# Criss-cross attention on eight cores: the own projection in two parts round the transposes, and the Wv load and high-part copies at other places

### What is the reference?

```python
q = einsum('oc,bchw->bohw', Wq, x) + bq      # B=4, C=512, H=W=128, C//8 = 64 rows of q and k
k = einsum('oc,bchw->bohw', Wk, x) + bk
v = einsum('oc,bchw->bohw', Wv, x) + bv
energy_H = einsum('bchw,bciw->bhwi', q, k)   # column attention, the diagonal masked to -inf
energy_W = einsum('bchw,bchj->bhwj', q, k)   # row attention
attn = softmax(concatenate([energy_H, energy_W], -1), -1)
attn_H, attn_W = attn[..., :h], attn[..., h:]
out = einsum('bciw,bhwi->bchw', v, attn_H) + einsum('bchj,bhwj->bchw', v, attn_W)
return gamma * out + x
```

### Which lines change?

The own projection of a group (12 matmuls) is issued as six matmuls, the transposes of the group's second and later lines, and six matmuls. The load of Wv and of the bias moves one group later. ScalarE's copies of the high parts of Wv and of the first column tile get other places among the last groups' work, and GpSimd's low parts and VectorE's bias scaling follow. The first `keep_busy` run after the last row sums has 18 transposes where it had 12.

```diff
--- before.py
+++ after.py
@@ -50,8 +50,8 @@
 O_RING = 4
 PAD = 1024
 AHEAD = 7
-WV_AT = NR - 8
-WV_SPLIT = NR - 6
+WV_AT = NR - 7
+WV_SPLIT = NR - 5
 FIRST_COLS_AT = NR - 6
 LATE = 4
 START_BUSY = 34
@@ -496,20 +496,17 @@
                     wait(pool, own_ok, g * 4)
                     own_low(row(g + 2))
                 keep_own(row(g))
-                if g == NR - 4:
+                if g == NR - 3:
                     own_kept(g)
                     wv_low(0)
                     wv_low(1)
-                if g == NR - 3:
+                if g == NR - 2:
                     own_kept(g)
                     wv_low(2)
-                if g == NR - 2:
-                    own_kept(g)
-                    wv_low(3)
-                    xc_low(c0, 0)
 
             pool.wait_ge(own_ok, NR * 4 - 2)
-            for r in range(1, LINES):
+            wv_low(3)
+            for r in range(LINES):
                 xc_low(c0, r)
 
             pool.wait_ge(gbv_ok, 1)
@@ -635,20 +632,22 @@
                 turn_even(turn)
                 if g + 5 >= NATIVE and row(g + 5):
                     own_high(row(g + 5))
-                if WV_SPLIT <= g < WV_SPLIT + 2:
-                    wv_high(2 * (g - WV_SPLIT))
-                    wv_high(2 * (g - WV_SPLIT) + 1)
-            xc_high(c0, 0)
-            xc_high(c0, 1)
+                if g == WV_SPLIT:
+                    wv_high(0)
+                    wv_high(1)
             keep_lower(row(NR - 2))
             exps(row(NR - 3))
             pt_high(row(NR - 3))
-            xc_high(c0, 2)
-            xc_high(c0, 3)
+            wv_high(2)
+            wv_high(3)
             keep_lower(row(NR - 1))
             exps(row(NR - 2))
+            xc_high(c0, 0)
             pt_high(row(NR - 2))
+            xc_high(c0, 1)
+            xc_high(c0, 2)
             exps(row(NR - 1))
+            xc_high(c0, 3)
             pt_high(row(NR - 1))
 
             act.wait_ge(zw_ok, (NR - 2) * PAIRS)
@@ -840,11 +839,10 @@
                     keep_sums(now, 0)
                     keep_sums(now, 1)
                 turn_odd(turn)
-                if g == NR - 5:
-                    scale_bias()
             top_energy(row(NR - 3))
             keep_upper(row(NR - 2))
             keep_sums(row(NR - 4), 0)
+            scale_bias()
             top_energy(row(NR - 2))
             keep_upper(row(NR - 1))
 
@@ -934,24 +932,26 @@
                                                 x_block(g, ck)[:, half * PAIRS:(half + 1) * PAIRS, WH:P],
                                                 start=ck == 0, stop=ck == CK - 1)
 
-            def project_own(g):
+            def project_own(g, part=range(CK)):
                 bank = ps_y[g.s][:, 0:OWN].rearrange("p (r n) -> p r n", r=LINES)
                 if g.n < NATIVE:
-                    for ck in range(CK):
+                    for ck in part:
                         last = nc.tensor.matmul(bank, wqk[:, ck, :], x_block(g, ck)[:, :, 0:WH],
                                                 start=ck == 0, stop=ck == CK - 1)
-                    last.then_inc(qk_mm, 1)
+                    if part[-1] == CK - 1:
+                        last.then_inc(qk_mm, 1)
                     return
                 if g.n == NATIVE:
                     pe.wait_ge(wsplit, 2)
 
                 pe.wait_ge(own_lo_ok, g.n - NATIVE + 1)
-                for ck in range(CK):
+                for ck in part:
                     nc.tensor.matmul(bank, wqk_hi[:, ck, :], own_part(t_hi, g, ck), start=ck == 0, stop=False)
                     nc.tensor.matmul(bank, wqk_lo[:, ck, :], own_part(t_hi, g, ck), start=False, stop=False)
                     last = nc.tensor.matmul(bank, wqk_hi[:, ck, :], own_part(t_lo, g, ck), start=False,
                                             stop=ck == CK - 1)
-                last.then_inc(qk_mm, 1)
+                if part[-1] == CK - 1:
+                    last.then_inc(qk_mm, 1)
 
             def energies(g):
                 if g.cols:
@@ -1080,8 +1080,9 @@
                 if weigh and now:
                     transpose_exps(weigh)
                 turn_x(project, 0, 1)
-                project_own(project)
+                project_own(project, range(CK // 2))
                 turn_x(project, 1)
+                project_own(project, range(CK // 2, CK))
                 if weigh and not now:
                     transpose_exps(weigh)
                 if energy:
@@ -1102,7 +1103,7 @@
             energies(c0)
             transpose_stats()
             row_sums(row(NR - 1))
-            keep_busy(ps_y[0], 12)
+            keep_busy(ps_y[0], 18)
             transpose_exps(c0)
             keep_busy(ps_y[0], 8)
             column_sums(c0, 0)
```

### What does the profiler show before the change?

The page is one execution under the profiler, slowest core; times in us unless marked ns, Lnnn a source line. Parts: engine busy times, 40 slices in busy tenths (PEclk is TensorE's granted clock), DMA queues, the critical chain, the costliest instruction groups (busy, mean ns, idle before and its releaser), DMA issues.

```text
span 502.9 us, 11364 instructions; the slowest of 8 cores (497.4 to 502.9 us)
## 1 busy us (share of the span) xinstructions
PE 478.9 (95%) x3220; PEld 366.2 (73%) x3220; DVE 307.7 (61%) x616; ACT 224.0 (45%) x589; POOL 282.4 (56%) x293
## 2 busy tenths in 40 slices
PE   7999999999999998689999999999999999999997
PEld 6766666666666666347778787877887777777885
DVE  0445555555555556347667777776777676768673
ACT  1446565656565656454334424442443244334410
POOL 1246666666666667634576466646664765476460
PEclk9999999999999999899999999999999999999999
DMA  7999999999999999948547435643663366346222
GB/s 196 307 340 318 293 327 316 319 299 331 312 316 297 326 322 326 296 105 258 227 167 252 160 154 191 250 144 139 221 250 123 136 248 229 116 160 252 84 85 83
DMA packets 26535, 116.60 MB, mean 232 GB/s; under 512 B 3004, under 2 KB 3004, under 8 KB 16124
## 3 DMA queue, kind: packets, MB, share of 16 engines
q1 hardware_dynamic: 26476, 115.88, 69.3%
HBM read 82.18 MB, written 33.55 MB: 230 GB/s over the span
## 4 chain that ended last, share of the span: by engine, by line
PE 81%; ACT 6%; DMA 5%; issue 5%; DVE 1%; SPq 1%; ACTq 0%; DVEq 0%
PE ps_y L1065 12%; PE ps_y L1067 12%; PE ps_y L1066 12%; PE ps_t L1020 6%; PE ps_t L1055 6%; PE ps_z L1012 6%; PE ps_p L998 4%; DMA tiles<-x_cols 3%; PE ps_z L1037 3%; PE ps_z L1038 3%; PE ps_z L1039 3%; PE ps_y L932 3%; ACT probs L559 2%; PE ps_y L952 2%; PE ps_y L951 2%
## 5 line engine op out<-in xcount | busy, mean ns | idle before, releaser
L473 POOL TENSOR_TENSOR x_lo<-tiles,x_hi 128x512 fp32r<-128x512 f32 x64 | 82.8, 1294 | 112.1 <-ACT x_hi L584 111.9
L1065 PE MATMUL ps_y<-wv_hi,t_hi 128*128 128x512 f32 x256 | 106.3, 415 | 0.6 <-DVE t_lo L785 0.6
L594 ACT ACTIVATE t_hi<-ps_t 128x512 fp32r<-128x512 f32 x64 | 38.1, 595 | 148.0 <-PE ps_t L1055 147.9
L1067 PE MATMUL ps_y<-wv_hi,t_lo 128*128 128x512 f32 x256 | 101.1, 395 | 0.0
L1066 PE MATMUL ps_y<-wv_lo,t_hi 128*128 128x512 f32 x256 | 101.0, 395 | 0.0
L467 POOL TENSOR_TENSOR t_lo<-tiles,t_hi 128x1024 fp32r<-128x1024 f32 x27 | 63.8, 2361 | 52.8 <-ACT t_hi L530 52.8
L479 POOL TENSOR_TENSOR xb<-tiles,gbv 128x512 f32<-128x512 f32 x64 | 82.3, 1287 | 1.3 <-DVE ost L815 1.3
L815 DVE SCALAR_TENSOR_TENSOR ost<-ps_y,scale,xb 128x512 f32<-128x512 f32 x64 | 48.0, 750 | 45.9 <-PE ps_y L1067 45.9
L461 POOL COPY qk_own<-qk_row 64x128 f32<-64x128 f32 x126 | 51.7, 410 | 35.0 <-DVE qk_row L703 22.8
L1012 PE MATMUL ps_z<-row_lines,joined 128*64 128x512 f32 x256 | 63.1, 609 | 2.0 <-DMA row_lines<-x_lines 1.8
L780 DVE COPY row_lines<-ps_t 128x512 f32<-128x512 f32 x38 | 26.3, 691 | 60.9 <-PE ps_t L1020 60.9
(11 more groups left out here) (79 smaller groups left out, 827.1 us busy)
## 6 DMA issues: line engine op xcount, KB each, us to landing
tiles<-x_rows SPq DMA_DIRECT2D x31, 1024.0 KB, 14.1
row_sums<-ost SPq DMA_DIRECT2D x64, 256.0 KB, 10.5
tiles<-x_cols SPq DMA_DIRECT2D x16, 1024.0 KB, 7.6
tiles<-row_sums SPq DMA_DIRECT2D x15, 1024.0 KB, 6.2
out<-ost SPq DMA_DIRECT2D x15, 1024.0 KB, 4.5
row_lines<-x_lines SPq DMA_DIRECT2D x14, 512.0 KB, 15.3
row_lines<-x_lines SPq DMA_DIRECT2D x16, 256.0 KB, 15.1
row_lines<-x_lines SPq DMA_DIRECT2D x2, 1024.0 KB, 15.7
```

The costliest lines, as they stand in the source:

```text
L473: nc.gpsimd.tensor_tensor(x_lo[:, r, :], x_col(c, r), f32(x_hi[:, r, :]), ALU.subtract).then_inc(xcl_ok, 1)
L1065: nc.tensor.matmul(bank, t_hi[:, r, l], wv_hi[:, ck, :], start=ck == 0, stop=False)
L1067: last = nc.tensor.matmul(bank, t_lo[:, r, l], wv_hi[:, ck, :], start=False, stop=ck == CK - 1)
```

### How long did it take before?

| quantity | value |
|---|---|
| median of 3 runs | 504.75 us (504.57 to 504.98) |
| profiled execution, its own time | 504.43 us |
| its span, slowest core (core 5) | 502.9 us |
| spans of cores 0 to 7 | 502.6, 499.7, 501.5, 497.4, 497.9, 502.9, 497.9, 502.6 us |
| granted TensorE clock of cores 0 to 7 | 0.996, 0.997, 0.995, 1.0, 1.0, 0.996, 1.0, 0.993 |
| PE busy | 478.9 us (95%) |
| DVE, ACT, POOL busy | 307.7 (61%), 224.0 (45%), 282.4 us (56%) |
| chain that ended last | PE 81%, ACT 6%, DMA 5%, issue 5% |
| DMA issue to landing, `tiles<-x_rows`, 1,024 KB | 14.1 us |

### What did the forecast say?

In the row stage two limits lie close: TensorE, busy 38.65 of 40 us, and DMA at share 1.00. Terms 1 + 4.2 + 1.7 + 0.5 - 1 = 6.4 us off 504.75 give 498.3 us, between 493.5 and 502.0.

### What happened to the run time?

The kernel needs nearly the same time, 0.4% less.

The changed kernel took 502.29 us (501.47 to 503.06, 5 runs), the kernel before 504.75 us (503.89 to 505.89, 5 runs) on the same chip: ratio 0.996, with a 95% interval of 0.9945 to 0.9975. It is faster by 2.0 us by the ratio and 2.5 us by the medians, where 6.4 us were forecast. Executions in which one die ran at a lower granted clock are left out of every median and ratio in this document, and a ratio, estimated over all that remain, can differ by up to 0.0015 from the quotient of two medians.

A forecast was written before the change was run, and what follows sets the result against it.

The forecast's parts named there:

- The split projection takes the short waits away, counted at 1 us: Row stage: ScalarE starts about 0.7 us sooner, most short waits for exponentials go; saturated DMA leaves 1 us of gain.
- The long wait of 4.2 us goes: End of row stage: exponentials move ahead of the high part of the first column tile, landing near 204.4; 4.2 us gained.
- The full clock gives 1.7 us back: After the long idle the granted clock was 0.83 over 10 us; at full clock 1.7 us are gained.
- The wait of 1.8 us for lines goes, since Wv is no longer ahead of them: TensorE's wait for loaded lines in the row stage goes, but the queue holds the next lines; 0.5 us counted.
- The last lines take 1 us back: End of row stage: last lines land when DMA has moved the same bytes, near 215 us; an estimated 1 us lost.
- The way to the other side, Wv landing too late for its copy: Late Wv delays exponentials, TensorE idles as long, clock falls, second wait for last lines: 506 us; chance of slower 0.06.

### Why the prediction of 498.3 us was wrong

**The main cause of the measured gain** is that the exponentials no longer stand behind the first column tile's load in ScalarE's order. Before, ScalarE stood in front of that load up to its landing near 204 us, and TensorE waited up to 4.2 us for the exponentials behind it; in the changed kernel no core waits more than 0.4 us at once for them. With the projection left whole and only the moved Wv load, the new places of the copies and the longer run of filler transposes left of the change, the ratio was 0.9957 (0.9940 to 0.9973); the whole change, on another chip, gave 0.996. Which of these three parts gives how much was not measured apart; that it is the new order rests on the wait that went.

**The missing rest** is 4.3 us of the 6.4 in the profiled executions, where the slowest core went from 502.9 to 500.8 us. It has two parts.

The first part is a new wait behind the start of the column stage. SyncE's row of issues between the two stages begins when the store of group 27's row sums has landed, runs in the changed kernel nearly without a pause through 14 small copies and 8 stores, waits for the last store to land, and ends with the load of the second tile's row sums, near 231 us. Before, that load was issued at 229.5 to 234.7 us, TensorE came to the column stage at 225 to 231 us, and it never had to wait, though the loaded sums were ready only 0.2 to 0.9 us ahead of it. Now it comes at 223 to 227, the load only 1.2 us sooner in the mean; the eight cores wait 0.38 to 2.75 us, and on three of them the clock's lower level behind the wait costs 1.5 to 1.8 us more. The stretch from the first projection to the end grew from 272.0 to 272.3 us over the cores to 272.5 to 276.7. Had it stayed at 272.2, the slowest core would have been core 7 at 499.0 us (its start at 226.8 plus 272.2, an estimate): 1.8 us of the measured time. With 14 small copies left out (the first tile was then computed with older content in those rows) this wait was gone and the stretch 272.0 to 272.6 us. The ratio, on another chip, was 0.9927 (0.9901 to 0.9953) in place of 0.996 (0.9945 to 0.9975).

The second part, about 2.5 us, is that the start itself came sooner by less than forecast where it counts: the latest first projection of the eight cores went from 230.65 to 226.78 us, 3.9 us and not 6.4. On core 7, now the last to start, a wait of 3.05 us for loaded lines took the place of one of 3.3 us for the exponentials, and the granted clock between 205 and 215 us was 0.66 before and after.

Point by point:

- *The split projection takes the short waits away, counted at 1 us.* They went (4.9 us between 45 and 185 us, replaced by 2.6 us of waits for lines), but with the split alone the ratio was 0.9997 (0.9987 to 1.0008). That the DMA holds the pace was right, the 1 us was not there: group 27's store was issued 5.0 us sooner in the mean of the cores (199.0 to 194.0), yet the early load, which waits for it to land, was issued at 209.0 us before and at 209.6 after.
- *The long wait of 4.2 us goes.* It did; on core 0 all waits for exponentials are 0.4 us together, and the first Wv projection came 6.6 us sooner, on core 5 8.0 us. The terms for this place, 4.2, 1.7 and 0.5 us, fit core 0. In the mean of the cores it came 3.4 us sooner.
- *The full clock gives 1.7 us back.* Not over the cores: between 205 and 215 us the granted clock is 1.00 on cores 0, 4 and 5, but 0.66 to 0.83 on the other five, four of them behind a wait for loaded lines (up to 3.05 us, on core 7). The mean over the cores went from 0.88 to 0.82. The idle time ahead of the lower clock had a new releaser.
- *The wait of 1.8 us for lines goes, since Wv is no longer ahead of them.* It did not: TensorE waits 6.9 us for lines on the slowest core, in six waits. With TensorE ahead of a queue at a DMA share of 1.00 to 1.02, the wait moved to the next load.
- *The last lines take 1 us back.* The direction was right, the size too small: on cores 1 and 7 one wait for lines at 204 to 206 us took 2.8 and 3.05 us.
- **The step that failed:** what the start of the column stage wins was carried to the end whole. No term was set for the loads that the column stage's first tiles need, so the second tile's load, which had been in time only because the stage began late, was overlooked. Its term is 4.7 us lost on core 0 (276.7 - 272.0), 2.4 us in the mean, and an estimated 1.8 us on the time of the slowest core.
- **A second step that failed:** all was priced on the slowest core. Cores 3, 4 and 6 had almost none of the long wait (0.8 to 1.1 us), and their spans went *up*, from 497.4, 497.9 and 497.9 us to 499.8, 499.5 and 498.0. The metric is the slowest core, so even a perfect repair of the others would have stopped near where these stood before, 497.9 us, 5.0 us below the slowest. What the slowest core reached at the start of the column stage is 3.9 us.
- *The way to the other side, Wv landing too late for its copy:* it did not happen. ScalarE waits for Wv at most 0.6 us (core 3), not at all on core 0, and no core waits more than 0.4 us at once for exponentials.

The Trainium skill, page "DMA: Bandwidth & Descriptors", section "Issuing engines are not separate DMA queues", says that DMAs started by ScalarE, SyncE or GpSimd run on the same 16 DMA engines and interleave, and that starting them on several engines at once only saves the sequencer's time to start them, which is usually small beside the DMA. No run here tests the interleaving by itself. With GpSimd issuing the last stores, the second tile's load was issued sooner, but the first tile's copies came later and the ratio was 1.0051. In this kernel the issuer's time was not small: 14 copies of 8 KB took SyncE 9.26 us.

### What carries over to other kernels?

Before pricing a wait that a change takes away, follow the other queues of that moment too: which load was in time only because the engine came late, and by how much (here by 0.2 to 0.9 us over the cores). Where the DMA share is 1.00 for a whole stage, count nothing for a compute engine that gets ahead until a run shows it; here it waited for the next load. And price the change on the cores that lose least as well as on the slowest, since these set what the slowest can come down to.

### What did the hardware show that was not expected?

- A small copy held its issuer longer than a large store: one of 8 KB held SyncE for 0.57 us (14 of them took 9.26 us), an output of 1,024 KB held it for 0.34 us.
- With GpSimd issuing 8 stores at about the same time, SyncE's issues of small copies took 0.57 to 1.67 us each, and 14 of them 12.57 us in place of 9.26. What stretched them was not isolated.
- A store of 256 KB needed 14.9 us to land where the DMA share was 1.02 (194.2 to 209.1; the share is of 195 to 205 us), and 5.0 us behind a stretch with a share of 0.46 (225.9 to 230.9; the share is of 215 to 225 us).
- Idle times of TensorE of nearly the same length did not all lower the granted clock: after 1.96 us on core 2 it was 0.66 between 240 and 245 us, after 2.08 us on core 5 it stayed at 1.00.
